# Spreading the softmax sums with a matmul in place of a VectorE shuffle, in a Perceiver-style block on one core

## The diff under test

The shuffle is replaced by a matmul with a constant matrix `sel`, loaded by one more DMA of 64 KB per layer: column r of `sel` picks row 16 of r's block of 32 partitions. The matmul is an operation `("S", batch)` in `ORDER` with a bank of its own, behind the weighting of the next batch's first group; VectorE copies the result from PSUM to `sums`, and the reciprocals wait for that copy. The order of the other operations changes in one place: the output projection `W` now stands behind the weighting `P` of its step and no longer before it. The first layer's bias row now waits for the matrix's DMA too.

```diff
--- before.py
+++ after.py
@@ -215,7 +215,7 @@
                     ins.then_inc(transposed, 1)
 
 
-def cross_attention(nc, tag, x_sb, ident, pair_mask, ctxT, wq, wk, wv, wo, bq, bv, bo, source=None, returned=None):
+def cross_attention(nc, tag, x_sb, ident, x_sel, pair_mask, ctxT, wq, wk, wv, wo, bq, bv, bo, source=None, returned=None):
     NG = (KT + 1) // 2
     NMB = 4
     QUADS = 4
@@ -285,13 +285,15 @@
             ops.append(("C",))
         if g == NG - 1 and u + 1 < B:
             ops.append(("T", u + 1))
+        if s > 0:
+            ops.append(("P", s - 1))
+        if g == 1 and u > 0:
+            ops.append(("S", u - 1))
         if g == 5 and u % 2 == 0 and u > 0:
             ops.append(("W", u // 2 - 1))
-        if s > 0:
-            ops.append(("P", s - 1))
         return ops
 
-    ORDER = PROLOGUE + [op for s in range(STEPS) for op in step_ops(s)] + [("P", STEPS - 1), ("W", B // 2 - 1)]
+    ORDER = PROLOGUE + [op for s in range(STEPS) for op in step_ops(s)] + [("P", STEPS - 1), ("S", B - 1), ("W", B // 2 - 1)]
     AT = {op: n for n, op in enumerate(ORDER)}
     READS = {"act": 0, "dve": 0}
     READ = []
@@ -309,6 +311,7 @@
         bv_sb = sb(f"{tag}_bv", [P, GROUPS])
         bo_sb = sb(f"{tag}_bo", [P, D])
         mask = sb(f"{tag}_mask", [P, 2])
+        sel = sb(f"{tag}_sel", [P, P])
         raw = sb(f"{tag}_raw", [P, 2, LKV])
         raw_hi = sb(f"{tag}_raw_hi", [P, 2, LKV + LKV % 2], F32R)
         raw_lo = sb(f"{tag}_raw_lo", [P, 2, LKV + LKV % 2], F32R)
@@ -356,7 +359,7 @@
         raw_hi_done = sem(f"{tag}_raw_hi_done")
         raw_lo_done = sem(f"{tag}_raw_lo_done")
         ctx_in = [sem(f"{tag}_ctx_in{j}") for j in range(2)]
-        NW = 3 if bo is not None else 1
+        NW = 4 if bo is not None else 2
 
         def load_x(sp, j):
             if source is not None:
@@ -378,6 +381,7 @@
             load_x(sp, 3)
             sp.dma_start(raw[:, 1, :], ctxT[1, :, :]).then_inc(ctx_in[1], 16)
             sp.dma_start(wo_sb[:, :, :], wo).then_inc(w_in, 16)
+            sp.dma_start(sel[:, :], x_sel).then_inc(w_in, 16)
             if bo is not None:
                 sp.dma_start(bv_sb[:, :], bv).then_inc(w_in, 16)
                 sp.dma_start(bo_sb[:, :], bo.partition_broadcast(P)).then_inc(w_in, 16)
@@ -434,7 +438,6 @@
         max_done = sem(f"{tag}_max_done")
         score_ready = [sem(f"{tag}_score_ready{ph}") for ph in range(2)]
         exp_done = sem(f"{tag}_exp_done")
-        sums_done = sem(f"{tag}_sums_done")
         recip_done = sem(f"{tag}_recip_done")
         o_done = sem(f"{tag}_o_done")
         x_done = sem(f"{tag}_x_done")
@@ -563,9 +566,16 @@
                                                start=m == 0, stop=m == 2)
                 ins.then_inc(misc_ready, 1)
 
+            def spread_sums(op):
+                b = op[1]
+                dst = open_bank(op)
+                pe.wait_ge(w_in, 16 * NW)
+                read_out(pe, ("P", b * NG + NG - 1))
+                nc.tensor.matmul(dst[:, 0:GROUPS * LQ], sel[:, :], u_sb[:, b % 2, :, :].rearrange("p r q -> p (r q)"),
+                                 start=True, stop=True).then_inc(misc_ready, 1)
+
             def project_out(op):
                 dst = open_bank(op)
-                pe.wait_ge(w_in, 16 * NW)
                 pe.wait_ge(o_done, 2 * op[1] + 2)
                 for r in range(GROUPS):
                     ins = nc.tensor.matmul(dst[:, 0:D], oT[:, r, :, :].rearrange("p b q -> p (b q)"), wo_sb[:, r, :],
@@ -684,11 +694,14 @@
                     bias_row(("C",))
                 if g == NG - 1 and u + 1 < B:
                     turn_maxes(("T", u + 1))
+                if s > 0:
+                    weigh(("P", s - 1))
+                if g == 1 and u > 0:
+                    spread_sums(("S", u - 1))
                 if g == 5 and u % 2 == 0 and u > 0:
                     project_out(("W", u // 2 - 1))
-                if s > 0:
-                    weigh(("P", s - 1))
             weigh(("P", STEPS - 1))
+            spread_sums(("S", B - 1))
             project_out(("W", B // 2 - 1))
 
         @block.scalar
@@ -913,20 +926,19 @@
                 made(dve, op)
                 nc.vector.tensor_copy(shift[:, b % 2, :], bank(op)[:, 0:2 * P]).then_inc(dve_free, 1)
 
-            def spread_sums(b):
-
-                read_out(dve, ("P", b * NG + NG - 1))
-                nc.vector.stream_shuffle(sums[:, :], u_sb[:, b % 2, :, :].rearrange("p r q -> p (r q)"),
-                                         [DH] * (P // QUADS)).then_inc(sums_done, 1)
+            def keep_sums(op):
+                made(dve, op)
+                nc.vector.tensor_copy(sums[:, :], bank(op)[:, 0:GROUPS * LQ]).then_inc(dve_free, 1)
 
             HALF = GROUPS * LQ // 2
 
-            def invert(b, half):
-                dve.wait_ge(sums_done, b + 1)
+            def invert(op, half):
+                read_out(dve, op)
                 of = slice(half * HALF, (half + 1) * HALF)
                 nc.vector.reciprocal(recip[:, of], sums[:, of]).then_inc(recip_done, 1)
 
-            def divide(b):
+            def divide(op):
+                b = op[1]
                 dve.wait_ge(recip_done, 2 * b + 2)
                 nc.vector.tensor_tensor(oT[:, :, b % 2, :], u_sb[:, b % 2, :, :],
                                         recip[:, :].rearrange("p (r q) -> p r q", q=LQ), ALU.mult).then_inc(o_done, 1)
@@ -1018,9 +1030,9 @@
                     for j in TRAIL + LEAD:
                         keep_max(("M", u + 1, g, j))
                 if g in (2, 3) and u > 0:
-                    invert(u - 1, g - 2)
+                    invert(("S", u - 1), g - 2)
                 if g == 4 and u > 0:
-                    divide(u - 1)
+                    divide(("S", u - 1))
                 if s == 0 and bo is not None:
                     keep_bias(("C",))
                 if g == NG - 1 and u + 1 < B:
@@ -1030,17 +1042,17 @@
                 if s == ROOTS_AT + 1 and returned is not None:
                     for j in range(1, TURNS):
                         invert_root(j)
-                if g == 5 and u % 2 == 0 and u > 0:
-                    add_out(("W", u // 2 - 1))
                 if s > 0:
                     gather(("P", s - 1))
                 if g == 1 and u > 0:
-                    spread_sums(u - 1)
+                    keep_sums(("S", u - 1))
+                if g == 5 and u % 2 == 0 and u > 0:
+                    add_out(("W", u // 2 - 1))
             gather(("P", STEPS - 1))
-            spread_sums(B - 1)
+            keep_sums(("S", B - 1))
             for half in range(2):
-                invert(B - 1, half)
-            divide(B - 1)
+                invert(("S", B - 1), half)
+            divide(("S", B - 1))
             add_out(("W", B // 2 - 1))
 
 
@@ -2781,7 +2793,7 @@
 
         def xattn(i, returned=None):
             w = {k: a[f"x{i}_{k}"] for k in ("wq", "wk", "wv", "wo", "bq", "bv")}
-            cross_attention(nc, f"x{i}", x_sb[:, :, :], ident, a["x_mask"], a["ctxT"],
+            cross_attention(nc, f"x{i}", x_sb[:, :, :], ident, a["x_sel"], a["x_mask"], a["ctxT"],
                             bo=a["x0_bo"] if i == 0 else None, source=(a["x"], a["ident"]) if i == 0 else None, returned=returned, **w)
 
         prob = sb("m_prob", [P, 2, NT])
@@ -2843,6 +2855,10 @@
     arr = {"x": i["x"].reshape(TOK, D), "ident": np.eye(P, dtype=f)}
     arr["ctxT"] = i["ctx_512"].transpose(0, 2, 1)
 
+    sel = np.zeros((P, P), f)
+    for r in range(P):
+        sel[r // 32 * 32 + DH, r] = 1
+    arr["x_sel"] = sel
     arr["x_mask"] = np.array([[float(r // DH % 2 == s) for s in range(2)] for r in range(P)], f)
 
     def xattn(n, wq, wk, wv, wo, bq, bv):
```

## The computation

```python
x = x + _L0_xattn_ref(_layernorm(x), ctx_512, ctx_512, ...)   # x (32, 64, 256), ctx (32, 1601, 128)

qh = (q @ Wq + bq).reshape(B, LQ, HEADS, D_K).transpose(0, 2, 1, 3)
kh = (k @ Wk + bk).reshape(B, LKV, HEADS, D_K).transpose(0, 2, 1, 3)
vh = (v @ Wv + bv).reshape(B, LKV, HEADS, D_K).transpose(0, 2, 1, 3)
scores = jnp.einsum('bhqd,bhkd->bhqk', qh, kh) * scale
attn = jax.nn.softmax(scores, axis=-1)
out = jnp.einsum('bhqk,bhkd->bhqd', attn, vh)
concat = out.transpose(0, 2, 1, 3).reshape(B, LQ, D_MODEL)
return concat @ Wo + bo
```

## Where the time went without the edit

| what | value |
|---|---|
| time, median of 3 | 3736.47 us (3732.94 to 3739.25) |
| the profiled execution's own time | 3732.94 us |
| its span in the profile | 3730.9 us |
| mean granted TensorE clock | 0.953 |
| PE busy | 3454.5 us (93%) |
| DVE busy | 2511.4 us (67%) |
| ACT busy | 2216.9 us (59%) |
| POOL busy | 1473.9 us (40%) |
| `x_sums` shuffles on DVE | 64, median 442 ns |

### Its profile

The page is one execution under the profiler, slowest core; times in us unless marked ns, Lnnn a source line. Parts: engine busy times, 40 slices in busy tenths (PEclk is TensorE's granted clock), DMA queues, the critical chain, the costliest instruction groups (busy, mean ns, idle before and its releaser), DMA issues. The chain is left out here.

```text
span 3730.9 us, 135338 instructions
## 1 busy us (share of the span) xinstructions
PE 3454.5 (93%) x58130; PEld 2890.5 (77%) x58131; DVE 2511.4 (67%) x4356; ACT 2216.9 (59%) x3479; POOL 1473.9 (40%) x1409
## 2 busy tenths in 40 slices
PE   9999999999794799989999999999879899999988
PEld 6888888888684566668888888887358788888967
DVE  5777777777544122168677777775689788888864
ACT  5666666666552122146666666666767877778632
POOL 4433333333033000055333333331068788888600
PEclk9999999999996899979999999999979999999989
DMA  2000100000007100111000001000011111111100
GB/s 82 30 30 30 39 30 30 30 30 21 11 1 280 37 30 31 55 53 51 30 30 30 30 30 39 30 21 28 4 37 46 40 42 42 43 42 43 35 25 22
DMA packets 60156, 148.22 MB, mean 40 GB/s; under 512 B 8210, under 2 KB 28466, under 8 KB 59218
## 3 DMA queue, kind: packets, MB, share of 16 engines
q1 hardware_dynamic: 56530, 131.57, 10.9%
q0 software_dynamic: 3072, 8.39, 0.7%
HBM read 123.15 MB, written 16.78 MB: 38 GB/s over the span
## 5 line engine op out<-in xcount | busy, mean ns | idle before, releaser
L799 ACT ACTIVATE x_probs<-x_score_ps 128x1024 f32<-128x1024 f32 (+1 forms) x896 | 814.9, 961 | 633.7 <-PE x_score_ps L625 626.0
L904 DVE TENSOR_REDUCE x_maxes<-x_misc_ps 128x1 f32<-128x512 f32 (+1 forms) x1792 | 1020.6, 626 | 29.7 <-PE x_misc_ps L543 25.2
L2448 POOL TENSOR_TENSOR b_drive<-b_b_all,b_dtx 128x1024 f32<-128x1024 f32 x256 | 602.7, 2369 | 307.5 <-DVE b_dtx L2542 176.3
L836 POOL CAST x_kT_hi<-x_kT 128x512 fp32r<-128x512 f32 (+1 forms) x448 | 254.3, 568 | 1154.4 <-ACT x_kT L702 1060.7
L2505 DVE TENSOR_TENSOR_SCAN b_state<-b_decay_ps,b_drive 128x512 f32<-128x512 f32 x512 | 602.9, 1214 | 45.7 <-issue 19.9
L619 PE MATMUL x_score_ps<-x_qz,x_kT 32*128 32x128 f32 x13312 | 589.8, 277 | 1.3 <-issue 0.9
L619 PEld LDWEIGHTS x_score_ps<-x_qz,x_kT 32*128 32x128 f32 x13312 | 500.2, 182 | 4.2 <-issue 1.8
L590 PE MATMUL x_misc_ps<-x_probs,x_v 128*32 128x64 f32 x26624 | 464.7, 221 | 0.0
L590 PEld LDWEIGHTS x_misc_ps<-x_probs,x_v 128*32 128x32 f32 x26624 | 392.4, 110 | 77.8 <-issue 38.5
L2279 PE MATMUL b_acc_ps<-ident,b_read 128*128 128x128 f32 x3072 | 417.2, 282 | 16.9 <-DVE b_xc L2528 16.9
L543 PE MATMUL x_misc_ps<-x_kT_hi,x_qz_hi 32*128 32x512 f32 (+1 forms) x2048 | 425.2, 404 | 5.6 <-DVE x_u L949 2.2
(11 more groups left out here) (316 smaller groups left out, 5903.3 us busy)
## 6 DMA issues: line engine op xcount, KB each, us to landing
x_raw<-in_ctxT SPq DMA_DIRECT2D x64, 800.5 KB, 4.5
b_b_all<-b_b_rows SPq DMA_DIRECT2D x128, 256.0 KB, 3.3
m_w<-in_m_w SPq DMA_DIRECT2D x16, 704.0 KB, 20.2
m_w<-in_m_w SPq DMA_DIRECT2D x8, 768.0 KB, 21.5
m_slot_rows<-m_zero SPq DMA_DIRECT2D x1, 4992.0 KB, 17.6
m_block_rows<-m_slot_rows SPq DMA_DIRECT2D x39, 128.0 KB, 2.0
m_slot_out<-m_out SPq DMA_DIRECT2D x39, 128.0 KB, 1.7
x<-in_x SPq DMA_DIRECT2D x4, 512.0 KB, 6.6
```

The costliest lines, as they stand in the source:

```text
L799: nc.scalar.activation(probs[rows, s % 2, js, 0:n], score_ps[rows, js, 0:n], ACT.Exp).then_inc(exp_done, 1)
L904: nc.vector.tensor_reduce(maxes[:, c:c + m, j, k0 // NB], bank(op)[:, 0:m * even].rearrange("p (c k) -> p c k", c=m)[:, :, 0:kn], AX.X, AL ...
L2448: nc.gpsimd.tensor_tensor(drive[:, h % 3, :, :], b_all[:, k % 2:k % 2 + 1, :].broadcast_to([P, 2, NB]), dtx[:, half * 2:half * 2 + 2, :], ...
```

## On the chip

The kernel now needs 1.2% more time.

| what | before | after |
|---|---|---|
| time, median of 4 | 3737.86 us (3732.94 to 3744.57) | 3781.38 us (3778.08 to 3783.90) |
| ratio | | 1.0116, 95% interval 1.0102 to 1.0131 |
| span in the profile | 3730.9 us | 3777.9 us |
| mean granted TensorE clock | 0.953 | 0.955 |

The kernel is 43.5 us slower (38 to 49 us by the interval). The forecast was 34 us more and a time of 3770 us, at most 3781: the direction was right, the size too small, and the time lies 0.4 us above the range.

What follows compares the result with a forecast made beforehand. The prediction took TensorE to bound both cross-attentions; 29 us for 62 matmuls, 3 for width changes and 2 for the layers' ends sum to 34 us more, 3770 us, with a range of 3760 to 3781 us.

Steps and rivals of the forecast that it cites:

- TensorE sets the pace of both cross-attentions: Steady part of both cross-attentions: TensorE busy 200.00 and 199.89 of 200 us, so work added to its stream is paid in full.
- The shuffle for a copy is a trade of nothing on VectorE: VectorE, per batch: loses a shuffle of 0.44 us, gains a PSUM copy priced at 0.42 us; about zero.
- No new stall: Copy and additional bank: copy follows VectorE's add, bank wanted again only after a block of score matmuls; no new stall expected.
- The price of the matmul itself, 0.47 us: TensorE's busy stream: one added f32 matmul per batch at 0.47 us, 62 of them, 29 us.
- The price of changing width, 3 us in all: TensorE's stream: 62 more changes between full-width and 32-column tiles cost little, estimated at 3 us.
- Moving the output projection behind the weighting adds none: Order of output projection and weighting on TensorE: the other order moves work and adds none.
- The ends of the layers, 2 us: Each layer's end, hop not hidden: matmul 0.87 us, copy 0.42 for shuffle 0.44, two hand-offs; about 1 us each, 2 in all.
- The rival, that the matmul fills waits hidden behind modelled ends: Every batch: new matmul fills real waits for banks or probabilities, only two tails remain; 3738 us; chance 0.05 within 0.2%.

## Looking back

### Why the prediction was right in direction and too small in size

**TensorE sets the pace of both cross-attentions, so the new matmul is paid in full: right.** TensorE is busy 199.7 to 200.0 of 200 us in stretches before and after. With the new matmul (it multiplies by the selection matrix) added to the kernel before as work alone, its result read by nobody and the shuffle kept, the kernel took 3771.7 us against 3734.4, and a batch grew by 0.60 to 0.63 us. That is the main cause of the measured slowdown: one more full-width (128x128) f32 matmul on the busy engine, 0.63 us from its start to the next group's for each of the 62 batches inside the stream, 39 us of the measured 43.5.

**The shuffle for a copy is a trade of nothing on VectorE: right.** The copy takes 0.425 us where the shuffle took 0.442, and VectorE is not what the stage waits for. No new stall was forecast for the additional bank and the copy either; together they add about 0.05 us a batch at most, the difference between the changed kernel and the one with the matmul as work alone.

**The price of the matmul itself, 0.47 us: nearly right.** It was read from the busy time of the output projection, four such matmuls in 1.89 us, which holds the tail of the last record. Start to start the records are 0.216 us apart, so two passes are 0.43 us; 62 of them are 27 us, not 29.

**The price of changing width, 3 us in all: this is the step that failed.** The prediction took 0.05 us for each of 62 changes, since the output projection's modelled end lay past the next group's start, 1.82 us after its own. That compares a modelled end with a start and says nothing of the change's cost: its four matmuls at 0.43 us are 1.73 us, and the 0.09 us left of the 1.82 are the way out. It also looked at the way out alone. Each new matmul between 32-wide neighbours (tiles of 32 columns in front, of 32 rows behind) pays 0.10 us on the way in and 0.09 on the way out, 62 x 0.20 = 12 us. Both stood in the trace before, on TensorE's timeline, for other operations. The way in, from the 32-row matmuls of the maxima to the full-width key projection:

```profile
402.55 0.50 PE L530 MATMUL x_misc_ps<-x_raw_hi,x_wk_hi 128*128 128x512 f32 x1
402.89 0.39 PE L530 MATMUL x_misc_ps<-x_raw_hi,x_wk_lo 128*128 128x512 f32 x1
403.12 0.40 PE L530 MATMUL x_misc_ps<-x_raw_lo,x_wk_hi 128*128 128x512 f32 x1
```

The first is 0.34 us ahead of the second, the second 0.23 ahead of the third. The way out, from the full-width values to the weighting, 0.21 us where 0.12 is the rule:

```profile
408.25 0.28 PE L562 MATMUL x_misc_ps<-x_wv_lo,x_raw_hi 128*128 128x256 f32 x1
408.36 0.28 PE L562 MATMUL x_misc_ps<-x_wv_hi,x_raw_lo 128*128 128x256 f32 x1
408.57 0.32 PE L590 MATMUL x_misc_ps<-x_probs,x_v 65*32 65x64 f32 x8
```

Three runs tie the 0.20 us to the place. With the selection matmul moved next to the full-width value projection (and the output projection back ahead of the weighting) its load started 0.12 us early, a batch grew by 0.43 to 0.45 us, and the kernel took 3765.9 us against 3734.4. With the matmul issued twice in one visit the two took 1.06 us where one took 0.63. And with the matmul added as work alone, with neither bank nor copy, its visit was 0.63 us too. That the way in is a weight load that nothing hides is read from the load's start, together with the matmul instead of 0.12 us ahead of it; what the way out consists of no run separates. The Trainium skill, "TensorEngine Tiling (Array Packing)", section "Key Properties", says that switching the tiling mode drains TensorE; a stop of 0.09 us on the ways out seen here agrees with that, but no run here tells a drain from a load that nothing hides. The Trainium skill, "TensorE: Matmul & The Clock Gate", section "LDWEIGHTS (loading the stationary operand)", puts a load at its columns / 1.2 ns, by which an estimate from that page is 107 ns for 128; the 0.10 us by which the first record's distance grows is of that size. The load's own record lasts 0.19 us in these traces, longer than that figure, and the traces decide for its duration; the 0.10 us are taken from the starts of the matmuls.

**Moving the output projection behind the weighting adds none: wrong.** Between values and weighting it had a full-width neighbour in front; behind the weighting it has 32-wide ones on both sides. Moved alone in the kernel before, it lengthened each batch that has it by 0.19 us (30.03 to 30.22 us) and the kernel by 8.4 us (4 to 15 by the interval); in the changed kernel it is 0.15 us, 30 x 0.15 = 4.5 us. The difference between 0.19 and 0.15 was not followed up.

**The ends of the layers, 2 us: right in the sum, not in every term.** It is 0.8 us per layer, 1.6 in all. The matmul was expected to take 0.87 us there, at the slower rate at which the last projection runs after its wait; its two records took 0.67 us, the second starting 0.29 us behind the first. The granted clock was 1.00 over that matmul, whose wait was 0.6 us, and 0.57 to 0.62 over the last projection, whose wait was 2.9 to 3.4 us.

**The rival, that the matmul fills waits hidden behind modelled ends: did not happen.** A batch grew by the whole 0.63 us of the visit and slightly more.

Put together: 27 + 12 + 4.5 + 1.6 = 45 us against 43.5 measured (38 to 49). The two width terms, 12 + 4.5 where 3 + 0 stood, are 13.5 us too small together; the matmul itself, at 29 for 27, gave 2 us of that back. How near the sum comes to the measured median is in part luck, as the interval is 11 us wide and single longer periods are not in it.

### What to carry to other kernels

On a stage that TensorE bounds, an operation is priced by where it stands in the stream, not by its shape alone: count the changes between full-width and 32-row or 32-column tiles before and after, and put full-width work next to full-width work. Moving this same matmul by one place saved 0.2 us of its 0.63 in every batch. Read prices start to start, the first record of a group apart from the rest, and never from a modelled end; and work that VectorE does in its slack for 0.44 us should not go to the engine that has none.

### What the runs showed of the hardware

- At the full granted clock a 128x128 f32 matmul over 256 columns is two records 0.216 us apart, 0.43 us; 256 columns of the split fp32r operands (`x_wv_hi`, `x_raw_lo`) are one record every 0.115 to 0.12 us.
- A change from 32-column or 32-row tiles to a full-width tile put 0.10 us ahead of the second record (0.320 in place of 0.216 us), and the change back 0.09 us (0.309 in place of 0.216), once per visit, with one matmul in it, two or four.
- The shortest batch periods of a fully busy TensorE come back within 0.02 to 0.07 us in each of six profiles, so one profile settles the 0.2 us a batch on which the argument rests, where the interval of the timed difference is 11 us wide.
